# A selective scan on eight cores: state rows at a stride of four, double convolution taps, and one subtraction moved to GpSimd

**Profile.** The page is one execution under the profiler, slowest core; times in us unless marked ns, Lnnn a source line. Parts: engine busy times, 40 slices in busy tenths (PEclk is TensorE's granted clock), DMA queues, the critical chain, the costliest instruction groups (busy, mean ns, idle before and its releaser), DMA issues.

```text
span 1538.3 us, 35060 instructions; the slowest of 8 cores (1531.9 to 1538.3 us)
## 1 busy us (share of the span) xinstructions
PE 1492.2 (97%) x13990; PEld 1176.0 (76%) x13990; DVE 1192.5 (78%) x1911; ACT 766.0 (50%) x1344; POOL 635.1 (41%) x411
## 2 busy tenths in 40 slices
PE   8999999999999998889899999999999998999999
PEld 8999999999999995344455555555555554899999
DVE  6777777776555556899999999999999999433444
ACT  0000000244343324787878787888878785354322
POOL 0000000000000000889888899889899888300000
PEclk9999999999999999999999999999999999999999
DMA  6845545245322311898879887898888887000001
GB/s 195 267 174 197 194 175 198 81 116 158 104 84 88 102 45 52 192 241 216 208 180 218 221 210 201 214 224 208 209 204 220 205 230 211 3 4 5 5 33 60
DMA packets 123347, 236.59 MB, mean 154 GB/s; under 512 B 26544, under 2 KB 109872, under 8 KB 123184
## 3 DMA queue, kind: packets, MB, share of 16 engines
q1 hardware_dynamic: 118288, 207.73, 50.5%
q10 hardware_dynamic: 4896, 26.62, 4.3%
HBM read 190.95 MB, written 43.35 MB: 152 GB/s over the span
## 4 chain that ended last, share of the span: by engine, by line
PE 49%; PEld 18%; DVE 15%; issue 12%; ACT 3%; DMA 1%; POOL 1%; DVEq 0%; PEldq 0%; SPq 0%; ACTq 0%; POOLq 0%
PE ps L282 18%; PEld ps L282 18%; PE ps L951 14%; DVE ps L699 7%; DVE da L727 5%; PE ps L799 3%; PE ps L747 3%; PE ps L476 2%; PE ps L676 2%; PE ps L677 2%; PE ps L498 1%; ACT da L689 1%; DVE parts L628 1%; DMA dsp<-delta_copy 1%; DVE da L725 1%
## 5 line engine op out<-in xcount | busy, mean ns | idle before, releaser
L282 PE MATMUL ps<-xparts,signs 128*128 128x392 f32 x3072 | 568.4, 347 | 5.5 <-DVE xparts L306 3.3
L282 PEld LDWEIGHTS ps<-xparts,signs 128*128 128x128 f32 x3072 | 566.5, 189 | 7.5 <-DVE xparts L306 4.0
L736 POOL TENSOR_TENSOR room<-da,bsp 128x896 f32<-128x896 f32 x224 | 442.1, 1977 | 67.7 <-DVE da L725 48.4
L727 DVE TENSOR_TENSOR_SCAN da<-da,ps 128x449 f32<-128x449 f32 (+1 forms) x336 | 355.5, 1072 | 3.2 <-ACT da L689 3.2
L1404 POOL MEMSET seld<- 128x2048 f32 x1 | 1.8, 1812 | 586.5 <-DVEq L193 586.5
L326 DVE BATCH_NORM_STATS2 stats<-ps 128x6 f32<-128x392 f32 x256 | 144.8, 567 | 103.2 <-PE ps L282 103.2
L689 ACT ACTIVATE da<-da,nega 128x448 f32<-128x448 f32 x336 | 211.9, 661 | 13.4 <-DMA da<-delta_copy 12.7
L699 DVE TENSOR_TENSOR ps<-ps,bsp 128x448 f32<-128x448 f32 x336 | 204.3, 608 | 11.8 <-PE ps L677 11.8
L676 PE MATMUL ps<-parts,seld 128*128 128x448 f32 x336 | 183.7, 547 | 18.5 <-DVE da L727 16.9
L971 DVE SCALAR_TENSOR_TENSOR pv<-ps,R 128x56 f32<-128x56 f32 (+1 forms) x394 | 95.3, 242 | 131.2 <-PE ps L951 127.9
L951 PE MATMUL ps<-pv,early 128*64 128x56 f32 x6600 | 193.3, 220 | 0.6 <-ACT pv L1001 0.6
(11 more groups left out here) (142 smaller groups left out, 1579.2 us busy)
## 6 DMA issues: line engine op xcount, KB each, us to landing
da<-delta_copy SPq DMA_DIRECT2D x336, 224.0 KB, 5.9
xpad<-in_x_pairs SPq DMA_DIRECT2D x31, 841.0 KB, 4.5
da<-delta_u_copy SPq DMA_DIRECT2D x112, 224.0 KB, 5.7
dsp<-delta_copy SPq DMA_DIRECT2D x112, 224.0 KB, 5.7
y_pairs<-yout ACTq DMA_DIRECT2D x30, 784.0 KB, 4.3
yin<-y_pairs SPq DMA_DIRECT2D x30, 784.0 KB, 4.4
delta_copy<-dlt SPq DMA_DIRECT2D x28, 224.0 KB, 2.4
delta_u_copy<-dlt SPq DMA_DIRECT2D x28, 224.0 KB, 7.2
```

Source lines behind the costliest of these rows:

```text
L282: mm = pe.matmul(ps[:, b * QT + q, 0:QN], signs[:, layer, kx * 2 + ab, :], xparts[:, b, part, q * QR + ab:q * QR + ab + QR, kx:kx + W], st ...
L727: v.tensor_tensor_scan(a, a, d, start, ALU.mult, ALU.add).then_inc(S["scan_done"], 1)
L736: g.tensor_tensor(prod[:, j % 8:j % 8 + 2, :], elements(j, 2, n), bsp[:, n % 2, 1:2, :].to_broadcast([P, 2, T]), ALU.mult).then_inc(S["pro ...
```

**Starting point.**

| what | before |
|---|---|
| time, median of three | 1539.83 us |
| the profiled execution's own time | 1540.31 us |
| its span, slowest core | 1538.3 us |
| PE, PEld busy | 1492.2, 1176.0 us |
| DVE busy | 1192.5 us |
| ACT busy | 766.0 us |
| POOL busy | 635.1 us |
| of 1000 to 1200 us: PE, DVE, ACT, POOL busy | 198.73, 197.69, 164.68, 181.76 us |
| 900 to 1200 us: all waits of DVE | 2.0 + 1.4 us, both on PE |
| 900 to 1200 us: longest wait of ACT, on a scan of DVE | 33.6 us in 12 times |

**Reference program.**

```python
xn = (xf - mu) / jnp.sqrt(var + EPS) * ln_g + ln_b
...
xz = jnp.einsum('gld,ed->gle', x, in_proj_w)
xi, z = jnp.split(xz, 2, axis=-1)
xc = jax.lax.conv_general_dilated(xi.transpose(0, 2, 1), conv_w[:, None, :], window_strides=(1,), padding=[(D_CONV - 1, 0)], feature_group_count=D_INNER)
u = jax.nn.silu(xc.transpose(0, 2, 1) + conv_b)
x_dbl = jnp.einsum('gld,ed->gle', u, x_proj_w)
dt, Bm, Cm = jnp.split(x_dbl, [DT_RANK, DT_RANK + D_STATE], axis=-1)
delta = jax.nn.softplus(jnp.einsum('glr,dr->gld', dt, dt_proj_w) + dt_proj_b)
A = -jnp.exp(A_log)

def step(h, inputs):
    d_t, u_t, B_t, C_t = inputs
    dA = jnp.exp(d_t[..., None] * A)
    h = h * dA + (d_t * u_t)[..., None] * B_t[:, None, :]
    y = jnp.einsum('gdn,gn->gd', h, C_t)
    return (h, y)
```

**Modification.** Four things. The rows of `da` start at offsets of four elements per image (2, 6, 10, 14 in place of 0 to 3, plus one in every second block), and `xrstd`, `u` and `drelu` start two elements into their rows. The normalized input `xn` is kept per image on all 128 partitions, with the image's 64 rows written twice by ScalarE, the second copy one pixel shifted; so one matmul applies two convolution taps, and each tile has two tap matmuls and not four. The layer norm's last step is thus four ScalarE instructions per pair of images and not one, two of them behind unit 7 and two behind unit 12. The low part of delta*u is formed by GpSimd behind unit 6, and not by VectorE behind unit 5.

```diff
-PE_AT = {0: ["tap0", "tap1", "last3"], 1: ["tap2"], 2: ["tap3"], 3: ["z", "step0"], 4: ["project"],
+PE_AT = {0: ["tap0", "last3"], 1: ["tap2"], 3: ["z", "step0"], 4: ["project"],
...
-ACT_AT = {5: ["high", "silu", "u", "z", "exp", "evacuate"], 6: ["relu"], 8: ["dt"], 9: ["bc0"],
-          10: ["line0", "dt2"], 11: ["lnc"], 12: ["shift"], 14: ["bc1", "lnv"], 15: ["line1", "convolved"]}
-DVE_AT = {2: ["gate"], 5: ["low"], 6: ["row0"], 9: ["row1"], 14: ["log"],
+ACT_AT = {5: ["high", "silu", "u", "z", "exp", "evacuate"], 6: ["relu"], 7: ["shift0"], 8: ["dt"], 9: ["bc0"],
+          10: ["line0", "dt2"], 11: ["lnc"], 12: ["shift1"], 14: ["bc1", "lnv"], 15: ["line1", "convolved"]}
+DVE_AT = {2: ["gate"], 6: ["row0"], 9: ["row1"], 14: ["log"],
           15: ["ln_sum"]}
-POOL_AT = {0: ["delta_u"], 3: ["times_rstd"], 14: ["delta"]}
+POOL_AT = {0: ["delta_u"], 3: ["times_rstd"], 6: ["low"], 14: ["delta"]}
...
+SKEW, STRIDE = 2, 4
...
-            xrstd = sb(m, "xrstd", [P, 2, T])
-            xn = sb(m, "xn", [P, PAIRS, 3 + 2 * T])
-            u = sb(m, "u", [P, 4, T])
+            xrstd = sb(m, "xrstd", [P, 2, 2 * SKEW + T])[:, :, SKEW:SKEW + T]
+            xn = sb(m, "xn", [P, N, 3 + 2 * T])
+            u = sb(m, "u", [P, 4, 2 * SKEW + T])[:, :, SKEW:SKEW + T]
...
-            drelu = sb(m, "drelu", [P, T])
+            drelu = sb(m, "drelu", [P, 2 * SKEW + T])[:, SKEW:SKEW + T]
...
-            da = sb(m, "da", [P, UN, T + N])
+            da = sb(m, "da", [P, UN, T + SKEW + STRIDE * (N - 1) + 2])
...
+        def left(i):
+
+            return SKEW + STRIDE * (N - 1 - i)
+
         def elements(j, n, tile):
 
             i, kt = place(tile)
-            lo = N - 1 - i + (kt + 1) % 2
+            lo = left(i) + (kt + 1) % 2
             return da[:, j:j + n, lo:lo + T]
...
-            mm = pe.matmul(tmp_bank(("u", tile)), wtap[:, i % 2, k, :], span(xn[:, i // 2], kt % 2 * T + k, T, kt % 2),
-                           start=(k == 0), stop=(k == 3))
-            if k == 3:
+            mm = pe.matmul(tmp_bank(("u", tile)), wtap[:, i % 2, k // 2, :], span(xn[:, i], kt % 2 * T + k, T, kt % 2),
+                           start=(k == 0), stop=(k == 2))
+            if k == 2:
...
-            if kt % 2:
-
-                a.activation(xn[:, p, 0:3], xcen[:, n % 2, T - 3:T], ACT.Identity, bias=vec_c(1), scale=vec_c(0))
-            a.activation(xn[:, p, k:k + T], xcen[:, n % 2, :], ACT.Identity, bias=vec_c(1), scale=vec_c(0))\
-                .then_inc(S["xn_ready"], 1)
+            for half in halves:
+                own = slice(C * half, C * half + C)
+                for rows, on in ((own, 0), (slice(C - C * half, P - C * half), 1)):
+                    if kt % 2:
+
+                        a.activation(xn[rows, 2 * p + half, 0:3 - on], xcen[own, n % 2, T - 3 + on:T], ACT.Identity,
+                                     bias=vec_c(1)[own], scale=vec_c(0)[own])
+                    done = a.activation(xn[rows, 2 * p + half, k - on:k - on + T], xcen[own, n % 2, :], ACT.Identity,
+                                        bias=vec_c(1)[own], scale=vec_c(0)[own])
+                done.then_inc(S["xn_ready"], 1)
...
-        def low_part(v, n):
-            v.wait_ge(S["high"], n + 1)
-            v.tensor_tensor(parts[:, n % 2, 1, :], dlt[:, 1, :], parts[:, n % 2, 0, :].bitcast(F32), ALU.subtract).then_inc(S["split"], 1)
+        def low_part(e, n):
+            e.wait_ge(S["high"], n + 1)
+            e.tensor_tensor(parts[:, n % 2, 1, :], dlt[:, 1, :], parts[:, n % 2, 0, :].bitcast(F32), ALU.subtract).then_inc(S["split"], 1)
```

More of the change, by code:

```diff
@@ L36 @@
 STEPS = H - 1
-PE_AT = {0: ["tap0", "tap1", "last3"], 1: ["tap2"], 2: ["tap3"], 3: ["z", "step0"], 4: ["project"],
+PE_AT = {0: ["tap0", "last3"], 1: ["tap2"], 3: ["z", "step0"], 4: ["project"],
          6: ["dt", "bc0"], 7: ["step1"], 8: ["sum0"], 10: ["conv0", "conv1", "conv2", "lnc"],
          11: ["conv3", "conv4", "over", "sum1"], 12: ["bc1"], 13: ["lnv"], 15: ["conv5", "sum2"]}
-ACT_AT = {5: ["high", "silu", "u", "z", "exp", "evacuate"], 6: ["relu"], 8: ["dt"], 9: ["bc0"],
-          10: ["line0", "dt2"], 11: ["lnc"], 12: ["shift"], 14: ["bc1", "lnv"], 15: ["line1", "convolved"]}
-DVE_AT = {2: ["gate"], 5: ["low"], 6: ["row0"], 9: ["row1"], 14: ["log"],
+ACT_AT = {5: ["high", "silu", "u", "z", "exp", "evacuate"], 6: ["relu"], 7: ["shift0"], 8: ["dt"], 9: ["bc0"],
+          10: ["line0", "dt2"], 11: ["lnc"], 12: ["shift1"], 14: ["bc1", "lnv"], 15: ["line1", "convolved"]}
+DVE_AT = {2: ["gate"], 6: ["row0"], 9: ["row1"], 14: ["log"],
           15: ["ln_sum"]}
-POOL_AT = {0: ["delta_u"], 3: ["times_rstd"], 14: ["delta"]}
+POOL_AT = {0: ["delta_u"], 3: ["times_rstd"], 6: ["low"], 14: ["delta"]}
 SP_AT = {1: ["copy"], 8: ["copy_u"], 5: ["ln_load"], 14: ["weights"]}
 ACT_FIRST = {0: ["shift_first"], 1: ["dt_first"], 2: ["log_first"], 9: ["high"]}
-DVE_FIRST = {5: ["log_first"], 10: ["low"]}
-POOL_FIRST = {4: ["delta_first"], 5: ["delta_u"]}
+DVE_FIRST = {5: ["log_first"]}
+POOL_FIRST = {4: ["delta_first"], 5: ["delta_u"], 10: ["low"]}
 PE_FIRST = {4: ["over_first"]}
@@ L126, in build @@
         wc = sb(ctx, "wc", [P, ncc])
-        wtap = sb(ctx, "wtap", [P, 2, 4, P])
+        wtap = sb(ctx, "wtap", [P, 2, 2, P])
         wdt = sb(ctx, "wdt", [P, P])
@@ L474, in conv_tap @@
                 wait_bank(pe, ("u", tile))
-                pe.wait_ge(S["xn_ready"], tile // 2 + 1)
-            mm = pe.matmul(tmp_bank(("u", tile)), wtap[:, i % 2, k, :], span(xn[:, i // 2], kt % 2 * T + k, T, kt % 2),
-                           start=(k == 0), stop=(k == 3))
-            if k == 3:
+                pe.wait_ge(S["xn_ready"], tile // 2 * 2 + i % 2 + 1)
+            mm = pe.matmul(tmp_bank(("u", tile)), wtap[:, i % 2, k // 2, :], span(xn[:, i], kt % 2 * T + k, T, kt % 2),
+                           start=(k == 0), stop=(k == 2))
+            if k == 2:
                 mm.then_inc(S["tmp_done"], 1)
@@ L485, in pe_task @@
                 i, kt = place(n)
-                mm = pe.matmul(out_, wcs("gate_in", i % 2, P), span(xn[:, i // 2], kt % 2 * T + 3, T, kt % 2),
+                own = slice(C * (i % 2), C * (i % 2) + C)
+                mm = pe.matmul(out_, wcs("gate_in", i % 2, P)[own], span(xn[own, i], kt % 2 * T + 3, T, kt % 2),
                                start=True, stop=True)
@@ L528, in act_task @@
             elif name == "lnc":
-                since(a, "xn_ready", n - 1)
+                since(a, "xn_ready", 2 * (n - 1))
                 a.activation(xsq[:, n % 2, :], src, ACT.Square).then_inc(S["squared"], 1)
@@ L560, in ln_scale, with ln_shift @@
             g.tensor_tensor(xcen[:, n % 2, :], xcen[:, n % 2, :], xrstd[:, n % 2, :], ALU.mult).then_inc(S["scaled"], 1)
-        def ln_shift(a, n):
+        def ln_shift(a, n, halves=(0, 1)):
             a.wait_ge(S["scaled"], n + 1)
@@ L714, in scan @@
             i, kt = place(n)
-            bank, lo = j % 4, N - 1 - i
+            bank, lo = j % 4, left(i)
             h = da[:, j, lo:lo + T + 1]
@@ L759, in project_out @@
             i, kt = place(n)
-            p, k = i // 2, 3 + kt % 2 * T
+            k = 3 + kt % 2 * T
+            own = slice(C * (i % 2), C * (i % 2) + C)
             pe.wait_ge(S["y_gated"], n + 1)
@@ L766, in project_out @@
                 pe.matmul(o, wcs("proj_out", 0, C), y, start=True, stop=False)
-                mm = pe.matmul(o, wcs("residual", i % 2, C), xn[:, p, k + odd:k + T:2], start=False, stop=True)
+                mm = pe.matmul(o, wcs("residual", i % 2, C)[own], xn[own, i, k + odd:k + T:2], start=False, stop=True)
             mm.then_inc(S["out_mm"], 1)
@@ L1128, in _ @@
                     pe.wait_ge(S["ready"], 3)
-                    for k in range(4):
+                    for k in (0, 2):
                         conv_tap(pe, n, k)
@@ L1242, in _ @@
             ln_relu(a, 1)
-            ln_shift(a, 0)
+            ln_shift(a, 0, (0,))
             act_task(a, "lnc", 1)
@@ L1250, in _ @@
             relu_after(a)
+            ln_shift(a, 0, (1,))
             a.preload_act_table_set("silu_and_others")
@@ L1300, in _ @@
                                 ln_relu(a, STARTED[tile - 1])
-                        elif name == "shift":
+                        elif name in ("shift0", "shift1"):
                             if tile - 2 in STARTED:
-                                ln_shift(a, STARTED[tile - 2])
+                                ln_shift(a, STARTED[tile - 2], (int(name[5:]),))
                         elif numbered(name, tile) is not None:
@@ L1328, in _ @@
             for s in range(2):
-                for k in range(4):
-                    v.tensor_tensor(wtap[:, s, k, :], wrs("conv_in", s, P), wrs("taps", k, P), ALU.mult)
+                own, other = slice(C * s, C * s + C), slice(C - C * s, P - C * s)
+                for k in range(2):
+                    v.tensor_tensor(wtap[own, s, k, :], wrs("conv_in", s, P)[own], wrs("taps", 2 * k, P)[own], ALU.mult)
```

(14 more changed lines are left out.)

**Predicted.** VectorE was taken to set the pace in the Mamba block's 28 tiles; per pair about 1.36 us saved less 1.0 us lost to waits on ScalarE, 0.4 us, about 6 us over 14 pairs, gave 1534 us, between 1520 and 1544.

**Effect.** New time over old: 1.0039, so close to no change.

The changed kernel took 1548.59 us (median of 15 runs) beside 1543.64 us of the kernel before in the same 15 rounds; by the undisturbed runs the ratio is 1.0039, 95% interval 1.0027 to 1.0052. So it is 0.4%, some 6 us, slower; the forecast was 1534 us, between 1520 and 1544. (Three of the 15 runs of each had a die at a lower clock and lie 25 to 140 us higher; the ratio leaves them out.)

A forecast was written before the change was run, and what follows sets the result against it.

The forecast's parts named there:

- VectorE set the pace: Mamba block, 28 tiles of about 25.0 us: VectorE is busy 197.69 of 200 us and waits for almost nothing.
- the low part gave 0.68 us per tile: Mamba block, VectorE: moving the low part away shortens its sequence by some 0.68 us per tile, unhindered 28 x 0.68 = 19 us.
- The matmuls saved count nothing: TensorE, each tile: two tap matmuls saved, 0.45 us each, counted as no gain because VectorE hardly waits on TensorE.
- GpSimd doesn't become the bound: GpSimd, each tile: gains 1.15 us of work; the stride's short product by C saves about 1.2 us, so it does not bound.
- ScalarE is the catch: Behind unit 7: copies add 2 x 0.6 us, edges 0.4; VectorE waits 0.65 to 1.05 us in odd tiles, 0.1 to 0.2 even.
- the forecast gain of 0.4 us per pair: Each pair of Mamba tiles: about 1.36 us saved less 1.0 us lost, 0.4 us; over 14 pairs about 6 us.
- The start of the stage: Mamba block's start: given no term of its own; the sum took 14 pairs of tiles, about 6 us in all.

**Why the prediction was wrong.**

The Mamba block's 28 tiles are told here as odd and even, since ScalarE's copies fall in the odd ones; VectorE's gate, the multiplication that closes a tile, marks them: "twenty tiles" run from the fifth gate to the 25th, and tile 1 from the first to the second. Lengths and waits are means over the eight cores where no core is named.

**The main cause of the measured outcome is ScalarE's copies of the normalized input.** The double taps (one matmul for two convolution taps) need four ScalarE instructions per pair of images where one did, and that took back all that VectorE won. With the double taps alone removed the kernel took 1529.61 us against 1539.88 us before (ratio 0.9923); with only the second, shifted copies left out (the convolution lacks the taps that read them) and all matmuls kept, 1534.96 us (0.9959); with the copies whole, 1.0039. So half of the copies are worth 0.8%, some 12 us: 7.0 us in twenty tiles (499.1 to 492.1 us), 1.7 us in tile 1, 2.7 us ahead of the first gate. The other half was not taken away by itself.

**VectorE set the pace, and the low part gave 0.68 us per tile, 19 us unhindered: too large.** VectorE's busy time fell 17.9 us, and even tiles came from 24.9 to 24.2 us. But with its waits taken off, VectorE's time for an odd and an even tile fell from 49.5 to 48.4 us, 1.1 us and not 1.36. And taken alone with the stride, the move made twenty tiles 5.9 us shorter (499.2 to 493.3 us), 0.3 us each. TensorE stood just behind: when the changed kernel got its two extra tap matmuls back, even tiles rose from 24.2 to 25.4 us on core 0 and VectorE's waits on TensorE from 3.5 to 14.9 us in 300 us. That VectorE had hardly waited on TensorE before said only that it was the slower of two nearly equal engines, not by how much.

**The matmuls saved count nothing: no gain of their own, but a condition for VectorE's.** With the old number of tap matmuls the changed kernel took 1566.62 us (ratio 1.015 in place of 1.0039), so without the saving the low part's gain could not have come through in the even tiles. The price was wrong too: two tap matmuls are four passes, and their rows fell by 27.3 us in 16 tiles, 1.7 us per tile and not 0.9. Against this, the residual's matmul now reads 64 rows, and the projection's rows rose from 19.9 to 38.2 us, 1.1 us per tile. With 128-row operands it took about 1 us again in place of 2.12 us, and the kernel's time did not follow (1547.04 us): VectorE's waits in odd tiles went over from TensorE to ScalarE, 0.53 and 0.61 us before that, 0.18 and 1.03 us after.

**GpSimd doesn't become the bound, as offsets 2 and 3 modulo 4 are the quick ones: right.** Its product by C took 1.79 us in the mean of all tiles, where it had been 1.77 or 2.1, and `u`, `xrstd` and `drelu`, two elements in, made three more instructions 0.98 us where they had been 1.15. And this part was needed for more than the prediction said: the low part moved without the stride gave 1555.59 us (1.009), since GpSimd, without gaps, held up a VectorE instruction of 0.68 us for up to 5.9 us.

**ScalarE is the catch, 2 x 0.6 us of copies ahead of unit 13's decay, 0.65 to 1.05 us of waiting in odd tiles and 0.1 to 0.2 us in even ones: the right mechanism, mis-sized.** This is the step that failed in the tiles. The copies took 0.75 us each start to start and not 0.6, the edge pieces 0.29 and not 0.2: 1.5 us, or 2.1 us with edges, between unit 9's decay and unit 10's. The old copy's own row had said 0.75 us. The Trainium skill, in "ScalarE: Activation LUTs", under "What ACT_TABLE_LOAD costs", gives 186 ns plus 0.833 ns per element and 93 ns for each pointer operand; with the two pointers here (bias and scale) that is an estimate of 745 ns for 448 elements and 375 ns for three, and the traces have 753 and 370 to 390 ns: it agrees. The number of partitions does not enter that sum, and the traces have 0.75 us for this instruction on 64 partitions as on 128.

VectorE had waited 0.02 us in an odd tile and 0.43 us in an even one. Now it waits 1.14 us in an odd one (0.61 us ended by ScalarE, 0.53 by TensorE) and 0.38 us in an even one, nearly all on ScalarE. With half of the copies left out the wait on ScalarE in odd tiles was 0.03 us, that on TensorE 0.65 us, and the odd tile 25.0 us. So odd tiles came out 0.7 us longer than before (25.7 against 25.0 us) and even ones 0.7 us shorter (24.2 against 24.9 us): of each pair the 1.1 us won in VectorE's own time went into 1.1 us more of waiting, and the forecast gain of 0.4 us per pair, 6 us over 14 pairs, became none (499.2 to 499.1 us in twenty tiles).

**The start of the stage: left out of the sum, which has 28 tiles alike.** This is the other step that failed, a term put at nothing without a reason. There the engines wait for one another in a chain, and ScalarE is on it. The waits of core 0 from 600 to 640 us, changed kernel (total, times, longest):

```profile
...
PE ps L483 <- ACT xn L589: 8.0, 2, 5.3
...
DVE ds L617 <- PE ps L504: 5.4, 1, 5.4
PE ps L502 <- ACT u L521: 4.3, 1, 4.3
DVE parts L641 <- ACT parts L637: 3.5, 1, 3.5
...
```

TensorE stood still for 5.3 us until the second image's rows were written. They come late because they are instructions of their own now, issued behind the first tile's softplus, and no longer part of the one instruction that wrote both images. ScalarE and TensorE, changed kernel, core 0:

```profile
606.37 1.53 ACT L589 ACTIVATE xn<-xcen,wc 64x448 f32<-64x448 f32 x2
...
608.04 3.33 PE L483 MATMUL ps<-xn,wtap 128*128 128x448 f32 x4 [5.33 <-ACT xn L589]
```

and before:

```profile
595.02 0.76 ACT L577 ACTIVATE xn<-xcen,wc 128x448 f32<-128x448 f32 x1
...
600.82 3.17 PE L476 MATMUL ps<-xn,wtap 128*128 128x448 f32 x8
```

Around this wait TensorE's granted clock fell (windows; the number behind GpSimd's is the clock):

```profile
600.00:605.00 5.00, 1.51 (x4) 0.30 (x2) 4.41 (x21) 4.89 (x7) 0.00 (x0) 0.87 0.00 0
605.00:610.00 5.00, 1.96 (x3) 1.17 (x4) 3.67 (x10) 4.11 (x6) 0.00 (x0) 0.50 0.14 52
610.00:615.00 5.00, 5.00 (x9) 1.76 (x9) 0.62 (x1) 2.15 (x4) 0.00 (x0) 0.61 0.69 187
```

while the kernel before had, on the same core:

```profile
600.00:605.00 5.00, 4.33 (x11) 2.08 (x12) 4.49 (x18) 4.88 (x8) 0.00 (x0) 1.00 0.00 0
605.00:610.00 5.00, 3.64 (x10) 1.49 (x9) 2.39 (x4) 3.65 (x7) 0.00 (x0) 1.00 0.25 92
610.00:615.00 5.00, 3.22 (x12) 1.67 (x10) 2.77 (x4) 2.74 (x4) 0.00 (x0) 1.00 0.96 252
615.00:620.00 5.00, 1.44 (x2) 0.84 (x3) 3.73 (x4) 4.33 (x9) 3.51 (x3) 0.50 0.96 213
```

0.50 is the lower of the clock's two levels, 1.2 GHz. The kernel before fell to it as well, but later, beside a wait of TensorE of 3.8 us. In the changed kernel the lower clock met the tap matmuls: their four passes took 3.33 us, where eight had taken 3.17 us. What the clock alone is worth was not measured. The stage's first two tiles took 6.4 us more. More matmuls did not mend it (tile 1 still took 27.4 us); half of the copies mended 4.4 us of it. This step alone would have turned the forecast gain of 6 us into none.

**Where the two rest.** The stretch ahead of the Mamba block was 1.3 us longer in the mean, with the cores' values (585.7 to 589.6 before, 586.4 to 590.9 after) overlapping, and some 0.9 us were lost from the 25th gate to the end. Neither was tried by itself. The last stretch, from the 28th gate on, was 216.8 and 217.6 us before and with single taps, 219.0 and 219.5 us in the changed kernel and with half of the copies, and 218.0 us with 128-row matmuls; no cause is shown.

**What to carry to other kernels.**

A work-sharing change on a tuned kernel is priced on every engine that it touches, in the slot where it lands: here VectorE, TensorE and ScalarE all stood within about a microsecond of each other in a 25 us tile, so a gain on one ended at the next, and copies added in front of an instruction with a microsecond to spare cost as much as the moved subtraction gave. Read the cost of a new instruction from the row of the same form, with its pointer operands, and do not halve it with the partitions. And look apart at the start of a stage, where the engines wait for one another: an instruction that is split there can leave its second half far behind in the queue, and TensorE, idle meanwhile, went on at a lower clock here.

**What the runs showed of the hardware.**

- A VectorE instruction with two SBUF inputs can wait for a whole row of GpSimd instructions: 5.77 us in place of 0.68 us, while GpSimd ran four of them without a gap. Another took 4.20 us on one core of the kernel before, and 4.6 us up to three times per core in that kernel with the double taps alone; with the stride none was seen. The Trainium skill, in "SBUF — State Buffer", under "Who interferes with whom", says that such an instruction contends with GpSimd's reads; the trace agrees, and shows that the wait is not limited to one GpSimd instruction.
- GpSimd's product of two SBUF operands took 1.77 or 2.1 us by the offset of one operand modulo four elements (2 and 3 quick, 0 and 1 slow); with two operands at equal offset 1.15 us against 0.98 us with one shifted by two elements.
- Matmuls of 128 rows and 64 columns into the two halves of a bank, in turn, ran side by side: eight passes of about 0.6 us each took about 1 us together. With every second pair on 64 rows only, the same eight took 2.12 us.
